# The end of a first stage: order of router and power rounds, and square roots on another engine

### What is the reference?

```python
def _spectral_normalize(W):
    u = jnp.ones((W.shape[0],), W.dtype) / jnp.sqrt(jnp.asarray(W.shape[0], W.dtype))
    def body(u, _):
        v = W.T @ u
        v = v / (jnp.linalg.norm(v) + 1e-12)
        u = W @ v
        u = u / (jnp.linalg.norm(u) + 1e-12)
        return (u, None)
    u, _ = jax.lax.scan(body, u, None, length=N_POWER_ITERS)
    ...
    return W / sigma
...
logits = jnp.dot(x.astype(jnp.float32), Wr) + br
aff = jax.nn.sigmoid(logits)
top_v, top_i = jax.lax.top_k(aff, K)
top_w = top_v / (jnp.sum(top_v, axis=-1, keepdims=True) + 1e-09)
```

### What was edited?

On TensorE the router product (`opening(3)`) goes ahead of the raw product of round 9, and the turn of the weights (`opening(7)`) ahead of the last sum; 18 filler products at the end go. On VectorE the top values come in `opening(4)` before round 9's squares, the weights in `opening(5)` ahead of round 10's. ScalarE loads the sigmoid's table ahead of three weight roundings. The square roots go from ScalarE to a GpSimd power with exponent 0.5 at the start of the first expert stage, and one weight split goes from VectorE to GpSimd.

```diff
+            if m.beside:
+                power_roots(e)
             mlp_order(m, "gpsimd", prep, ((0, front),), nothing, (), nothing)
...
         def power_sums(e):
             e.wait_ge(p_sum, ROUNDS)
-            nc.vector.tensor_scalar(rnn["sums"][:, :, :], SUMS, 0.0, None, ALU.max).then_inc(p_gain, 1)
+            nc.vector.tensor_scalar(rnn["sums"][:, :, :], SUMS, 1e-36, None, ALU.max)
+            nc.vector.memset(rnn["spare"][:, 0:1], 0.5).then_inc(p_gain, 1)
 
         def power_roots(e):
             e.wait_ge(p_gain, 1)
-            nc.scalar.activation(rnn["norm"][:, :, :], rnn["sums"][:, :, :], ACT.Sqrt).then_inc(p_norm, 1)
+            nc.gpsimd.tensor_tensor(rnn["norm"][:, :, :], rnn["sums"][:, :, :], rnn["spare"][:, 0:1, None].to_broadcast([P, ROUNDS, 6]),
+                                    ALU.pow).then_inc(p_norm, 1)
...
             power_next(e, 8)
+            lo_part(e, V.tensor_tensor, 1, 0)
             e.wait_ge(g_pconst, 2)
             ml_pads(e)
+            opening(4)
             power_products(e, 9)
-            lo_part(e, V.tensor_tensor, 1, 0)
+            lo_part(e, V.tensor_tensor, 1, 1)
             power_next(e, 9)
-            lo_part(e, V.tensor_tensor, 1, 1)
+            opening(5)
             power_products(e, 10)
-            opening(4, 5)
             power_sums(e)
-            lo_part(e, V.tensor_tensor, 1, 2)
...
             opening(2)
+            lo_part(e, nc.gpsimd.tensor_tensor, 1, 2)
...
             unrolled(LIN_DEPTH, todo)
+            S.preload_act_table(ACT.Sigmoid)
             for k in range(3):
                 hi_scalar(e, 1, k)
                 if k < 2:
                     opening(2 + k)
-            S.preload_act_table(ACT.Sqrt)
-            power_roots(e)
             S.preload_act_table(ACT.Silu)
             opening(7)
...
             power_sum(e, 8)
+            opening(3)
             power_raw(e, 9)
-            opening(3)
             keep_busy(banks[2], 4)
             power_sum(e, 9)
             power_raw(e, 10)
+            opening(7)
             power_sum(e, 10)
-            keep_busy(banks[2], 14)
-            opening(7)
-            keep_busy(banks[2], 4)
```

### What did one profiled run look like?

How to read it: one execution, slowest core, us unless ns; L and a number is a source line. 1 busy time by engine, 2 the same in 40 slices (tenths; PEclk the granted TensorE clock), 3 DMA queues, 4 the chain that set the end, 5 groups by cost and what they waited for, 6 DMA issues and landing times. The chain is left out here.

```text
span 593.0 us, 7605 instructions; the slowest of 8 cores (581.3 to 593.0 us)
## 1 busy us (share of the span) xinstructions
PE 501.6 (85%) x2392; PEld 342.7 (58%) x2392; DVE 404.0 (68%) x975; ACT 297.7 (50%) x509; POOL 283.7 (48%) x259
## 2 busy tenths in 40 slices
PE   7899899997877999999559855869497988897895
PEld 4698577885646777865224212344275856656673
DVE  5437767874345658743598899999958856766383
ACT  2622567665503576657655863448336545323252
POOL 3231156565361456654289768889305652100133
PEclk9859999999889899999859996898798999999898
DMA  7660242440010423420143232320012410000040
GB/s 161 140 175 19 67 149 79 124 143 18 2 36 3 146 91 115 131 94 1 30 116 108 88 93 55 90 85 37 2 48 60 116 27 1 1 1 1 1 105 22
DMA packets 36316, 41.25 MB, mean 70 GB/s; under 512 B 14303, under 2 KB 21724, under 8 KB 36276
## 3 DMA queue, kind: packets, MB, share of 16 engines
q1 hardware_dynamic: 36276, 40.77, 25.0%
HBM read 40.05 MB, written 0.70 MB: 69 GB/s over the span
## 5 line engine op out<-in xcount | busy, mean ns | idle before, releaser
L941 POOL TENSOR_TENSOR mlp_hl<-mlp_h,mlp_hh 128x512 fp32r<-128x512 f32 x95 | 122.3, 1290 | 112.3 <-ACT mlp_hh L884 112.2
L884 ACT ACTIVATE mlp_hh<-mlp_h 128x512 fp32r<-128x512 f32 x95 | 59.8, 630 | 61.4 <-PE bank L969 35.7
L1908 POOL TENSOR_TENSOR ssm_dbu<-ssm_du,ssm_bs 128x512 f32<-128x512 f32 x64 | 80.6, 1288 | 14.2 <-DVE ssm_st L1846 6.9
L948 PE MATMUL bank<-minus_half,identb 128*128 128x256 bf16 x574 | 83.8, 289 | 3.0 <-POOLq L409 2.3
L967 PE MATMUL bank<-mlp_xh,f_hi 128*128 128x512 f32 x182 | 76.2, 419 | 5.4 <-ACTq L2687 2.7
L2119 PE MATMUL bank<-ssm_sc,ident 128*128 128x512 f32 x128 | 66.9, 654 | 13.8 <-POOL ssm_sc L1918 12.0
L805 DVE SCALAR_TENSOR_TENSOR bank<-bank,bu_sb,mlp_sil 128x512 f32<-128x512 f32 x64 | 48.4, 756 | 39.1 <-ACT mlp_sil L896 38.9
L969 PE MATMUL bank<-mlp_xh,f_lo 128*128 128x512 f32 x182 | 72.7, 399 | 0.0
L968 PE MATMUL bank<-mlp_xl,f_hi 128*128 128x512 f32 x182 | 72.5, 398 | 0.0
L948 PEld LDWEIGHTS bank<-minus_half,identb 128*128 128x128 bf16 x574 | 58.5, 108 | 18.4 <-issue 6.1
L817 DVE TENSOR_TENSOR mlp_h<-bank,mlp_wb 128x512 f32<-128x512 f32 x88 | 60.9, 692 | 11.1 <-issue 5.0
(11 more groups left out here) (458 smaller groups left out, 882.9 us busy)
## 6 DMA issues: line engine op xcount, KB each, us to landing
mlp_wb<-mlp_rows SPq DMA_DIRECT2D x128, 128.0 KB, 3.0
ssm_bs<-ssm_rows SPq DMA_DIRECT2D x16, 512.0 KB, 3.7
mlp_wb<-mlp_rows SPq DMA_DIRECT2D x20, 256.0 KB, 4.2
ssm_cs<-ssm_rows SPq DMA_DIRECT2D x7, 256.0 KB, 4.4
st<-in_L_ffn_w SPq DMA_DIRECT2D x3, 512.0 KB, 5.4
st<-in_L_ffn_Wg SPq DMA_DIRECT2D x2, 512.0 KB, 7.3
st<-in_L_ffn_Wu SPq DMA_DIRECT2D x2, 512.0 KB, 9.3
st<-in_L_ffn_Wd SPq DMA_DIRECT2D x2, 512.0 KB, 8.4
```

Source lines behind the costliest of these rows:

```text
L884: nc.scalar.activation(D["hh"][:, b, :], D["h"][:, b, :], ACT.Copy).then_inc(m_hh, 1)
L941: nc.gpsimd.tensor_tensor(D["hl"][:, b, :], D["h"][:, b, :], D["hh"][:, b, :].bitcast(FP32), ALU.subtract).then_inc(m_hl, 1)
L948: nc.tensor.matmul(bank[:, 0:2 * P], identb[:, :], minus_half[:, :].bitcast(BF16), start=True, stop=True)
L1908: G.tensor_tensor(D["dbu"][:, u % DBU_RING, :], D["du"][c % 2][:, blk, :], D["bs"][:, g % 2, n % GROUP, :], ALU.mult).then_inc(s_dbu, 1)
```

### What were the times without the change?

| what | value |
| --- | --- |
| median of 3 runs | 590.52 us (588.46 to 593.04) |
| the profiled execution's own time | 594.81 us |
| span of its slowest core (core 0) | 593.0 us |
| spans of the eight cores | 581.3 to 593.0 us |
| window 54.8 to 65.7 us, the first stage's end: busy PE / DVE / ACT / POOL | 9.63 / 9.49 / 8.28 / 1.27 us |
| window 90 to 130 us, first experts: busy PE / DVE / ACT / POOL | 39.35 / 32.91 / 26.56 / 24.73 us |

### What was predicted before the run?

The prediction took TensorE, nearly always busy, to wait for GpSimd's first low part: 7.5 us later, less 0.4 us of rounding and what buffers hide, some 6.5 us remain, giving 597.0 us, range 589.3 to 600.5.

### Faster or slower?

Change in run time: +1.6%.

The changed kernel took 600.06 us (median of 4 runs, 598.48 to 607.31) against 591.78 us for the kernel before beside it (588.46 to 593.22): a ratio of 1.0157, with a 95% interval of 1.0102 to 1.0212. It is slower by 8.3 us.

What follows compares the result with a forecast made beforehand.

Steps and rivals of the forecast that it cites:

- The power's cost goes by columns: GpSimd, head of the expert stage: four columns cost 0.82 us more than a product, so 66 take about 13.6 us.
- the forecast's other side: GpSimd power: 0.82 us mostly fixed, ends within 5 us, only the earlier stage end is left, 590.1 us.
- The hold in front of the first low part: GpSimd, expert stage: power ends at 79.0, first low part starts at 80.3 instead of 72.81, 7.5 us later.
- The stage's end: End of the linear-attention stage: roots and two table loads leave the chain, ending it 0.2 to 0.9 us earlier, say 0.4.
- two table loads: ScalarE, end of the linear-attention stage: claimed to leave the last chain together with the roots (0.26 us).
- A busy TensorE can't catch up: TensorE, expert stage: needs the first low part and was busy 23.34 of 24.30 us, so the delay stays.
- rounding and buffers: Expert stage: deduction for 0.4 us of rounding and what buffers hide, from 7.5 us to some 6.5.
- The sum: Whole kernel: some 6.5 us slower, 597.0 us.
- The hold's term: Expert stage: the first low part's delay behind the GpSimd power, 7.5 us.

### Why was the prediction right and where it was wrong?

The kernel became slower, 600.06 us against 591.78 beside it (ratio 1.0157, interval 1.0102 to 1.0212). The main cause is the GpSimd power that takes the square roots at the head of the expert stage: it takes 10.91 us and holds back GpSimd's normalization and the first low part (what rounding leaves of the first slot's hidden values), which TensorE needs. The loss lies in one stretch: from ScalarE's copy of the turned first expert tile, near the end of the first stage, to the 18th low part of the expert stage. It took 56.14 us before and 65.44 in the changed kernel. With a product of the same shape in the power's place (0.30 us, so without the roots) it took 57.23 us, and the kernel came to a ratio of 1.0047 (1.0006 to 1.0088); a first run of it, at 1.0149, had the wide interval of 1.0038 to 1.0259, which overlaps that one. With the power alone moved, all else in the old order, the stretch was 62.77 us and the ratio 1.0149 (1.0046 to 1.0253).

- **The power's cost goes by columns: right in kind, too large in size.** The prediction put the whole difference between a 128x4 power and a 128x4 product, 0.82 us, on the columns and came to 13.6 us for 66. Measured: 10.91. From 4 columns (1.01 us) to 66 that is 9.90 us over 62 columns: a line through the two gives 0.16 us a column and about 0.37 us fixed. That a fixed cost dominates and the power ends within 5 us, the forecast's other side, is refuted.
- **The hold in front of the first low part: right in kind.** From first expert product to first low part the forecast was about 14.9 us (80.3 less 65.4), measured 11.98, before 6.98. The hold cost 5.0 us; the shorter power accounts for 2.7 of the 2.9 us of difference.
- **The stage's end, forecast 0.2 to 0.9 us earlier: wrong, this is the step that failed.** From the copy of the turned first tile to the first expert product it took 13.08 us instead of 10.96: 2.1 us later. The forecast counted durations on VectorE and ScalarE and left out what their order does to TensorE: its idle time and its clock stood in the sum at nothing. With the router's top values ahead of the squares of power round 9 on VectorE, TensorE stood still for 2.90 us; behind that its granted clock was 0.50 (1.2 GHz), and the last power step took 1.44 us instead of 0.81. With 18 fillers (products whose only use is to keep TensorE busy) in that gap, and the product for the power, the clock stayed at 1.00 on five of eight cores, and there the stage's end took 11.03 us: 2.05 us were the half clock. The Trainium skill, "TensorE: Matmul & The Clock Gate", in "What's actually happening", puts it so: "the default state is throttled, and activity releases the throttle." The trace agrees at the gaps, with 0.50 behind the one of 2.90 us and the one of 5.17, and 1.00 where fillers closed them; it does not on two cores of the run with 18 fillers, which stayed at 0.50 with TensorE busy. What the forecast took from ScalarE was real: in the old order, with the roots and their late table load gone, the stage's end took 10.12 us. But of the two table loads that it counted only the one at 63.80 us lay on the last chain, as ScalarE stood idle for 2.15 us ahead of the roots; and at full clock the new order gave the gain back (11.03).
- **A busy TensorE can't catch up: right, but it also loses more.** The forecast took 1.0 us off, for rounding and buffers, for which no row spoke. Instead TensorE, after 5.17 us of waiting, ran at half clock for some 6 us, and from first to 18th low part it took 40.38 us, 2.2 more than before. With the wait filled by 52 more fillers the clock stayed at 1.00 and the same stretch took 38.41.
- **The sum.** Forecast 6.5 us; measured over the stretch 2.1 + 5.0 + 2.2 = 9.3 us, and 8.3 us in the medians of the whole. The hold's term, too large by 2.9 us, hid part of two terms that were missing or had the wrong sign, both of them in the main the half clock (about 2 us each). That the total came out within 2 us of the measured loss is in part luck.

With the product in place of the power, the late stage end costs 1.1 to 1.4 us of its 2.1: the first low part then follows the first product after about 6 us instead of 6.98. Behind the power that slack is not there, and both of these kernels hold the gain of ScalarE's relief (0.84 us), which the changed kernel has only once; so the losses measured apart (1.1 and 6.6 us) come to less than 9.3. I read this from the stretches; no run was made for it.

### What carries over to other kernels?

Before moving a transcendental to GpSimd, price it by its columns from a row of the same operation, and put it where no other GpSimd work is awaited: here 66 columns cost 10.91 us against 0.26 us on ScalarE, ahead of work needed after 7 us. When an order on another engine is changed, look for the idle time that it opens on TensorE: behind a gap of 2.9 us the half clock cost 2 us. A gap is filled by measured filler time, back to back (0.11 us), not by the time of a short group (0.15).

### What did the runs show of the hardware?

A small VectorE instruction can wait for a GpSimd one that it has no dependence on. VectorE's timeline of the changed kernel, core 1:

```profile
57.75 1.36 DVE L432 TENSOR_TENSOR f0s_lo<-st0s,f0s_hi 128x128 fp32r<-128x128 f32 x1
...
61.06 0.99 DVE L739 TENSOR_SCALAR mlp_rsum<-mlp_sum 128x4 f32<-128x4 f32 x1
```

The second of them in the kernel before, core 0:

```profile
62.32 0.17 DVE L739 TENSOR_SCALAR mlp_rsum<-mlp_sum 128x4 f32<-128x4 f32 x1
```

L739, a sum with a constant, took 0.17 us there and 0.99 here (0.99 or 1.00 on all eight cores); it ends at 62.05 us, where GpSimd's weight split (59.70 and 2.34 us) ends at 62.04. The 128x128 split takes 1.36 us, where it took 0.28 before, and ends at 59.11, just behind GpSimd's split of the tile (57.10 and 1.86 us: 58.96), which itself took 1.27 before. The Trainium skill, "Advanced Engine Details and Errata", in "Mode Summary", says that the second VectorE port is shared with GpSimd and that GpSimd instructions and two-port VectorE instructions block each other. The trace agrees for L739, one input and both operands in SBUF. So the weight split that moved to GpSimd cost VectorE 0.8 us, ahead of the squares that TensorE waited for. With the power alone moved, and this split still on VectorE, L739 took 0.17 us; but its place in the order differs there too, so this is not taken apart from the rest. The 1.1 us of the 128x128 split are no new cost: in the kernel before, a 2x96 copy beside the same split of the tile took 1.31 us, where it takes 0.19 here.

The half clock can also last with TensorE busy: on core 5 of the kernel with 18 fillers at the stage's end the granted clock was 0.50 in each window of 2 us from 38 to 70 us, and TensorE was busy for 31.95 of the 32. What held it there, no run shows.
